# Gated cross-attention with experts: probs@V in front of the scores in the steps that end a head tile

**Profiler page.** The page is one execution under the profiler, slowest core; times in us unless marked ns, Lnnn a source line. Parts: engine busy times, 40 slices in busy tenths (PEclk is TensorE's granted clock), DMA queues, the critical chain, the costliest instruction groups (busy, mean ns, idle before and its releaser), DMA issues.

```text
span 1756.4 us, 34649 instructions
## 1 busy us (share of the span) xinstructions
PE 1722.9 (98%) x12672; PEld 1524.3 (87%) x12672; DVE 699.1 (40%) x1320; ACT 774.7 (44%) x1004; POOL 214.8 (12%) x301
## 2 busy tenths in 40 slices
PE   6999999999999999999999998899999999999998
PEld 5888888888888888888888887799999999999997
DVE  4323323323323333333333323445455454536453
ACT  4545545445445445455455455333333333333331
POOL 1111212212112112112112111000000000000000
PEclk9999999999999999999999999999999999999999
DMA  7767667677667677777677667335343534435341
GB/s 236 197 180 215 201 195 207 189 194 221 179 201 219 178 200 207 192 205 215 179 202 218 175 204 216 128 122 178 118 162 117 172 105 158 141 113 179 122 162 33
DMA packets 186663, 308.98 MB, mean 176 GB/s; under 512 B 23728, under 2 KB 134576, under 8 KB 186512
## 3 DMA queue, kind: packets, MB, share of 16 engines
q1 hardware_dynamic: 160256, 222.05, 44.3%
q0 software_dynamic: 26256, 84.95, 14.0%
HBM read 221.07 MB, written 85.85 MB: 175 GB/s over the span
## 4 chain that ended last, share of the span: by engine, by line
PE 96%; DMA 1%; DVE 1%; ACT 1%; SPq 1%; issue 0%; DVEq 0%; POOLq 0%; ACTq 0%
PE fill_ps L476 40%; PE fill_ps L610 18%; PE scores_ps L628 18%; PE scores_ps L508 9%; PE heads_ps L522 9%; PE fill_ps L574 1%; PE fill_ps L536 1%; DMA k_st<-k_scr 0%; DMA q_scr<-q_stage 0%; PE heads_ps L644 0%; PE fill_ps L644 0%; PE scores_ps L476 0%; DMA probs<-WKT_in 0%; ACT probs L692 0%; SPq L335 0%
## 5 line engine op out<-in xcount | busy, mean ns | idle before, releaser
L692 ACT ACTIVATE probs<-scores_ps 125x1792 f32<-125x1792 f32 x192 | 320.4, 1669 | 117.4 <-PE heads_ps L522 69.1
L610 PE MATMUL fill_ps<-wQ,wK 128*128 128x448 f32 x1536 | 329.6, 368 | 0.5 <-DVE wK L951 0.5
L476 PE MATMUL fill_ps<-ctx_hl,wK 128*128 128x250 f32 x2304 | 312.1, 285 | 10.4 <-DVE wK L839 8.2
L628 PE MATMUL scores_ps<-ctx_hl,wV 128*128 128x448 f32 x1536 | 317.1, 362 | 0.8 <-ACT x1nT L726 0.8
L476 PEld LDWEIGHTS fill_ps<-ctx_hl,wK 128*128 128x128 f32 x2304 | 286.1, 192 | 33.2 <-issue 30.0
L610 PEld LDWEIGHTS fill_ps<-wQ,wK 128*128 128x128 f32 x1536 | 286.7, 188 | 26.2 <-DVE wK L951 0.9
L628 PEld LDWEIGHTS scores_ps<-ctx_hl,wV 128*128 128x128 f32 x1536 | 287.4, 188 | 20.6 <-issue 0.9
L476 PE MATMUL fill_ps<-wV,ctx_hl 128*125 128x512 f32 x1152 | 287.2, 398 | 1.5 <-DVE wV L839 1.5
L476 PEld LDWEIGHTS fill_ps<-wV,ctx_hl 128*125 128x125 f32 x1152 | 209.1, 187 | 51.2 <-issue 1.7
L435 POOL DMA_DIRECT2D k_scr<-k_stage x192 | 139.5, 727 | 789.4 <-DVE k_stage L888 737.4
L508 PE MATMUL scores_ps<-q_st,k_st 96*125 96x224 f32 x1536 | 202.1, 274 | 11.3 <-ACT probs L692 4.1
(11 more groups left out here) (77 smaller groups left out, 1217.4 us busy)
## 6 DMA issues: line engine op xcount, KB each, us to landing
k_st<-k_scr SPq DMA_DIRECT2D x576, 125.0 KB, 3.0
v_sb<-w_in SPq DMA_DIRECT2D x96, 512.0 KB, 4.3
k_scr<-k_stage POOLq DMA_DIRECT2D x192, 250.0 KB, 3.7
ctx_raw<-ctxT_in SPq DMA_DIRECT2D x48, 500.0 KB, 5.3
q_st<-q_scr SPq DMA_DIRECT2D x192, 112.0 KB, 3.3
k_stage<-w_in SPq DMA_DIRECT2D x32, 512.0 KB, 3.6
q_scr<-q_stage POOLq DMA_DIRECT2D x64, 224.0 KB, 3.9
x_ln<-x_in SPq DMA_DIRECT2D x16, 448.0 KB, 4.9
```

Source lines behind the costliest of these rows:

```text
L476: last = pe.matmul(out_, lhsT(kt, a), rhs(kt, c), start=(kt == 0 and t == 0), stop=(kt == KT - 1 and t == 2))
L610: last = pe.matmul(hid_ps[k][:, 0:T], w1[:, slot, a, kt, k * P:(k + 1) * P], xt[:, d, kt, :], start=(kt == 0 and t == 0), stop=(kt == KT - ...
L628: last = pe.matmul(y_ps[:, dt, 0:T], w2[:, slot, a, k, dt * P:(dt + 1) * P], hid_hl[:, slot, d, k, :], start=(c == 0 and k == 0 and t == 0 ...
L692: nc.scalar.activation(probs[0:ST, s % 3], scores_ps[0:ST, :, 0:2 * L], ACT.Sigmoid, scale=SCALE).then_inc(s_probs, 1)
```

**Timings so far.**

- median of 3 runs: 1763.43 us (1759.42 to 1763.6)
- the profiled execution's own time: 1758.12 us
- its span: 1756.4 us
- mean granted TensorE clock: 0.995 of full speed
- TensorE matmul busy: 1722.9 us (98%)
- TensorE weight load busy: 1524.3 us (87%)
- ScalarE busy: 774.7 us (44%)
- VectorE busy: 699.1 us (40%)
- TensorE's share of the chain that ended last: 96%

**Reference program.**

```python
q = (layernorm(x) @ Wq.T).reshape(B, L, H, D) * D ** -0.5
k = (ctx @ Wk.T).reshape(B, -1, H, D)
v = (ctx @ Wv.T).reshape(B, -1, H, D)
probs = sigmoid(einsum('blhd,bshd->bhls', q, k))
o = einsum('bhls,bshd->blhd', probs, v).reshape(B, L, E) @ Wo.T
x = x + tanh(g_xattn) * o
x = x + tanh(g_ffn) * experts(layernorm(x))     # gelu(t @ w1 + b1) @ w2 + b2
```

**Patch.** In the steps 0, 3, 6 and 9 TensorE runs probs@V of the finished tile ahead of the step's scores, where it ran them behind. ScalarE copies the finished tile out of PSUM ahead of the step's sigmoid, where it copied it behind. Instructions, buffers and semaphores stay as they are.

```diff
             def body(b, h, par):            # TensorE
                 for s in range(STEPS):
-                    if attends(b):
-                        scores(b, s)
                     if s == 0 and follows(b):
                         heads(b - 1, 1 - par, KT - 1)
                     if s > 0 and s % 3 == 0 and attends(b):
                         heads(b, par, s // 3 - 1)
+                    if attends(b):
+                        scores(b, s)
                     for kind, i in fills_at(b, s):
...
             def body(b, h, par):            # ScalarE
                 nh, npar = (h, 1) if par == 0 else (h + 1, 0)
                 for s in range(STEPS):
-                    if attends(b):
-                        sigmoid(b, s)
                     if s == 0 and follows(b):
                         o_hi(b - 1, KT - 1)
                     if s > 0 and s % 3 == 0 and attends(b):
                         o_hi(b, s // 3 - 1)
+                    if attends(b):
+                        sigmoid(b, s)
                     if known(b, B) and s == 0:
                         gelu(0, 0)
                     for kind, i in fills_at(b, s):
```

**After the run.** Run time went up by 1.6%.

| | before | after |
|---|---|---|
| median of 5 runs, us | 1760.34 (1757.97 to 1763.6) | 1790.7 (1785.7 to 1793.31) |
| ratio, 95% interval | | 1.0164 (1.0148 to 1.018) |
| span of the profiled execution, us | 1756.4 | 1784.0 |
| mean granted TensorE clock | 0.995 | 0.998 |

The kernel is 1.6% slower, 30.4 us by the medians. The granted clock is no lower than before (0.994 to 0.998 in the five runs), so the time isn't the clock's.

A forecast was written before the change was run, and what follows sets the result against it. TensorE was taken to bound the attention part. Lost covers at steps 3 and 9, 1.78 x 16 = 28.5 us, plus 5 us of hand-overs, on 1763.4 us gave 1797 us, range 1786 to 1806.

The forecast's parts named there:

- TensorE bounds the attention part: Around the change TensorE's groups follow without idle time and instruction counts stay, so only waits and hand-overs can move the end.
- hand-overs: TensorE's switches between scores, probs@V and fills; the new ones were to add 0.3 us a batch, 5 us in all.
- At step 3 probs@V must wait for the copy of the last values: Step 3: even in front, probs@V can't start before about 663.6; TensorE idles and the scores are paid afterwards.
- Before, the sigmoid starts once the first pair of probs@V has read its buffer: Steps 3 and 9 before the change: the sigmoid then runs beneath the other pairs of probs@V.
- the 2.88 us: Steps 3 and 9: scores to scores through the sigmoid, as in the last batch, where no fill stood between.
- 1.37 us more at step 3 and 0.41 at step 9: Step 3 goes from 4.87 us to 1.37 more, step 9 from 4.87 to 5.28; together 1.78 x 16 = 28.5 us.
- the 0.3: Hand-overs per batch that idle time doesn't hide, using estimates of about 0.1 us for fill to probs@V and probs@V to scores.
- Steps 0 and 6 stay even: Steps 0 and 6 have more fills than steps 3 and 9, so they should lose nothing.
- All 16 batches alike, 16 times the loss of one: The 1.78 us lost at steps 3 and 9 was multiplied by 16 batches, giving 28.5 us.
- The earlier copy of the finished tile releases nothing: ScalarE's earlier copy of the finished tile frees nothing that TensorE waits for.
- The way to the other side: Strongest case against a loss: waits end earlier and both old hand-overs go, giving 1752 us; chance of faster 0.04.
- the old hand-overs: Both hand-overs of the kernel before, about 0.18 us in each of 64 steps, 11.5 us in all.

**Why the prediction was right, and the term that it lacked.**

The change made the kernel slower by 30.4 us (1760.34 to 1790.7 us, ratio 1.0164). The cause lies in steps 3 and 9 of the 12 of each batch: there probs@V of a finished tile runs, and a single fill, the projection K, keeps TensorE busy afterwards. Before, ScalarE's sigmoid started while probs@V ran and had ended when TensorE was through with both. Now the scores stand behind probs@V and the sigmoid behind the scores: it starts 3.58 us after probs@V, where it mostly started after 1.09, and TensorE runs out of work before it ends. In step 3 probs@V also waits for a copy of the last values, which the scores had covered. TensorE's waits for sigmoids and value copies rose from 4.1 to 29.0 us, and most batches take 2.11 us more.

1797 us was forecast, in a range of 1786 to 1806, which is 6.3 us above the median measured. Half of the 6.3 is the kernel before: its median over five runs is 1760.34 us, and the forecast started from 1763.4. The other half is the increase, 33.5 us in the forecast and 30.4 measured.

- *TensorE bounds the attention part, so only waits and hand-overs count.* Right: its busy time rose by 3.7 us, and its waits for sigmoids and value copies by 24.9.
- *At step 3 probs@V must wait for the copy of the last values, which the scores had covered.* Right: 16 waits, 11.7 us in all. With the change kept and only this wait moved ahead of the third pair of probs@V, which is the first to read those values, the kernel took 1778.81 us, 11.9 us less.
- *Before, the sigmoid starts once the first pair of probs@V has read its buffer.* Right at step 3, 1.09 us after probs@V started, in every batch. At step 9 it held in 11 of 16; in the others ScalarE came later, up to 1.84 us after, where a copy of context stood in front, and the sigmoid still ended 0.41 us or more ahead of the next scores.
- *At steps 3 and 9 the sigmoid starts only behind the scores, and one K fill doesn't fill the 2.88 us from scores through the sigmoid to the next scores.* Right: with the change it took 617.61 - 614.72 = 2.89 us at step 3 and 646.98 - 644.00 = 2.98 at step 9, with 34 waits for a sigmoid in place of 3. With the value wait moved as above and one Q fill moved from step 10 to step 9, 18 of them were left and the kernel took 1768.13 us, 10.7 us less again, in the new order of probs@V and scores.
- *1.37 us more at step 3 and 0.41 at step 9, and 0.3 a batch for hand-overs: 2.08 us in each batch.* Right in size: 2.11 by the timelines, 1.34 at step 3, 0.60 at step 9, and 0.17 at steps 4 and 10. Of the hand-overs step 9 shows 0.19: from the fill to probs@V 0.09, and the scores take 0.97 us up to the K fill behind them, not 0.87. The 0.17 are scores that now start behind a wait and take longer up to their fill (0.97 and 0.94 us, not 0.87). Nothing was forecast there, so that the 0.3, an estimate, came out is in part luck.
- *Steps 0 and 6 stay even.* Right but for step 6 at both ends: in step 0 the time from the value copy to the next scores was 7.67 us before and 7.68 after; in step 6, from the T fill ahead of it to the scores of step 7, 6.36 us in both. The first batch's step 6, which lacks the U fills, lost cover as step 9 did: its next scores idle 0.44 us for the sigmoid. The last batch's became 3.7 us shorter (12.56 to 8.88 us from the scores ahead of it to the scores behind it). Before, the scores had waited 2.79 us there for a DMA of their keys, which landed 5.14 us after the scores of step 5 had started. With the change the keys landed 2.93 us after that, and the scores, now behind probs@V, started after 5.29 and found them. Why the keys were less late is open; with the value wait moved too they landed after 4.34 us and the scores again didn't wait, with probs@V in front.
- *All 16 batches alike, 16 times the loss of one.* This step failed, and here lies the term that the sum lacked. The last batch's step 9 has no K fill and loses nothing, and its step 6 gained the 3.7 us. Together they make some 4.4 of the 6.2 us by which the span of the profiled executions grew less (27.6 us) than 16 x 2.11 = 33.8. One execution of each kernel was traced, so how much of the 3.1 us between the forecast increase and that of the medians they make is not shown.
- *The earlier copy of the finished tile releases nothing.* Right in the whole change: with TensorE's order alone changed, the kernel took 1787.15 us, nearly the same. But it isn't harmless by itself: with ScalarE's order alone changed it took 1782.01 us, 20.7 us more than the kernel before in the same set of runs (1761.3), as the sigmoid then waits for all of probs@V. The two parts lose the same cover, so their losses don't add up.

The way to the other side was that the old hand-overs go and the waits end earlier. The value wait and the sigmoid's came as forecast, and new hand-overs took the place of the old, as the even steps 0 and 6 show. The gain in the last batch, at the scores' wait for their keys, was not in it.

The profile before showed TensorE 98% busy and ScalarE 44%. The section "Optimization Strategy" of the Trainium skill's page "Perfetto Trace Analysis" says to find the gaps on the bounding engine and then make what they depend on start sooner or end faster. The trace agrees that the start counts: TensorE had 4.1 us of waits for the sigmoid before the change and 17.3 us after it (15.0 + 2.3), with a sigmoid of the same 1.67 us that started later.

**What to carry to other kernels.**

On an engine that is nearly full, ask of each instruction what it hides: the scores ahead of probs@V cost nothing because they gave the sigmoid an early start and covered the value copy. Before moving a consumer forward, list every wait at its head and find the work that ran while the wait ended; one wait may cover more data than the first instructions need, and can be split. And look at the batches at the ends one by one: the last had neither the same fills nor the same waits as the others. Compare the longest round trip (here scores, sigmoid, scores: 2.9 us) with what stands between in the poorest step, not in the average one.

**What the runs showed of the hardware.**

ScalarE started its next instruction before the record of the one before ended. With ScalarE's order alone changed the tile's copy runs from 608.52 for 0.35 us and the sigmoid starts at 608.76, 0.11 us ahead of its end; with TensorE's order alone changed the copy starts at 617.55, 0.11 us ahead of the sigmoid's end. Counting them one after the other was part of why the first of these kernels was forecast 7 us too slow. The section "What ACT_TABLE_LOAD costs" of the Trainium skill's page "ScalarE: Activation LUTs" says that back-to-back ACTIVATEs overlap by about 93 ns; here, where one of the two is a copy, the trace agrees, with 0.11 us.

In the kernel before, TensorE ran no matmul for 2.79 us in the last batch, and in the 4.16 us of the probs@V that came soon after, the granted clock was 0.59, for the most part the lower level (1.2 GHz, not 2.4); the same 48 matmuls took 2.48 us at 1.00. The runs of one kernel differ with the clock as well: with the late wait and the Q fill moved, one took 1761.53 us at a mean granted clock of 0.998 and another 1772.33 at 0.994.

In the changed kernel the next scores start 0.14 us after the sigmoid's end in step 9 (in all batches but the last, which has no K fill), and in step 3 of the first two and last two batches; in step 3 of the other 12 they start 0.05 or 0.06 us after it. What sets the difference was not tried.
